# Narrow scores over three banks, value products in a bank of the transposed scores

## The edit

A third bank, psO, joins the two of the narrow scores in iterations where this batch and the one before are narrow (`deep`). Half a head (two query tiles) takes the next of the three, and TensorE issues in slot t the second half of head t + 1 and the first half of head t + 2. A narrow batch's group of value products no longer goes to psO but takes a turn in the order of the two psT banks, and ScalarE's copy follows it there. The group stands behind the slot's scores in TensorE's list, where it stood ahead of them and of the half slot's layers.

```diff
@@ -324,9 +324,16 @@
 
             return s_p_read[k] if ending(b, t, B) else s_f_read
 
-        def scores_at(t, wide):
-
-            return psS[t % 2][:] if wide else psS[t // 2][:, t % 2 * SN:(t % 2 + 1) * SN]
+        def deep(b, new, old):
+
+            return 0 < b < B and not new and not old
+
+        def scores_at(h, t, wide, three):
+
+            if wide:
+                return psS[t % 2][:]
+            bank = (psS + [psO])[(2 * h + t // 2) % 3] if three else psS[t // 2]
+            return bank[:, t % 2 * SN:(t % 2 + 1) * SN]
 
         EARLY = [
             (u_sb[:], u_prev.unsqueeze(0).to_broadcast([P, B])), (idx_i, indices), (idx_ok[:], index_ok),
@@ -501,6 +508,7 @@
         def _(pe):
             p_used = [Count(), Count()]
             f_used = Count()
+            readers = []
 
             def bank(k):
 
@@ -626,17 +634,37 @@
                                            start=(c == 0), stop=(c == C - 1))
                         mm.then_inc(s_v, 1)
 
-            def scores(b, h, t, wide):
+            def scores(b, h, t, wide, three):
 
                 if h % 4 == 0 and t == 0:
                     pe.wait_ge(s_stack[h // 4], (b + 1) * 32)
                 i = b * (H * T) + h * T + t
 
-                if wide or t % 2 == 0:
+                half = 2 * h + t // 2
+                if three and t % 2 == 0:
+                    pe.wait_ge(s_max, i - 4 if half >= 3 else b * (H * T))
+                    if half == 2:
+                        after(pe, s_oc, (b - 1) * G)
+                elif wide or t % 2 == 0:
                     after(pe, s_max, i - 1 if wide or h + t == 0 else i - 2)
                 n = S if wide else SN
-                pe.matmul(scores_at(t, wide), Qs[0:KR, h, t * P:(t + 1) * P], Ks[0:KR, h, 0:n], start=True, stop=True)\
+                pe.matmul(scores_at(h, t, wide, three), Qs[0:KR, h, t * P:(t + 1) * P], Ks[0:KR, h, 0:n], start=True, stop=True)\
                     .then_inc(s_scores, 1)
+
+            def turn(sem_, read):
+
+
+                if len(readers) > 1:
+                    after(pe, *readers[-2])
+                readers.append((sem_, read))
+                return psT[len(readers) % 2]
+
+            def begin(b, old):
+
+                readers.clear()
+                if 0 < b <= B:
+                    i = (b - 1) * (H * T) + 9 * T
+                    readers.extend([(s_exp, i - 1), (s_exp, i)] if old else [(s_exp, 0), (s_exp, i - 2), (s_exp, i)])
 
             def scores_t(b, h, k, wide):
 
@@ -645,10 +673,9 @@
                     pe.wait_ge(s_mrow, (b * G + h // 4 + 1) * 48)
                 if b == 0 and h == 0 and k == 0:
                     pe.wait_ge(s_ones, H // 4)
-                i = b * (H * T) + h * T + k
-                after(pe, s_exp, i - 1)
-                pe.matmul(psT[k % 2][:], Ks[:, h, k * P:(k + 1) * P], Qs[:, h, :], start=True, stop=True)\
-                    .then_inc(s_st, 1 if wide else 2)
+                each = 1 if wide else 2
+                pe.matmul(turn(s_exp, b * (H * T) + h * T + each * (k + 1))[:], Ks[:, h, k * P:(k + 1) * P], Qs[:, h, :],
+                          start=True, stop=True).then_inc(s_st, each)
 
             def output_pair(b, h, k):
 
@@ -668,12 +695,12 @@
 
 
                 pe.wait_ge(s_vc, 2 * b + 2)
-                after(pe, s_oc, b * G + g)
                 pe.wait_ge(s_wmul, b * H + 4 * g + 4)
+                dst = turn(s_oc, b * G + g + 1)
                 for k in range(TN):
                     for i in range(4):
                         h = 4 * g + i
-                        mm = pe.matmul(psO[HP * i:HP * i + DH + 1, :], V[:, b % 2, k, h, :], prob_at(h, k, False),
+                        mm = pe.matmul(dst[HP * i:HP * i + DH + 1, :], V[:, b % 2, k, h, :], prob_at(h, k, False),
                                        start=(k == 0), stop=(k == TN - 1))
                         if k == TN - 1:
                             mm.then_inc(s_pv, 1)
@@ -754,17 +781,22 @@
 
             def slots(b, new, old):
                 is_a, is_f = b < B, 0 < b <= B
+                three = deep(b, new, old)
+                begin(b, old)
                 for t in range(16):
                     if t == 0 and is_a:
                         for k in range(T // 2 if new else T):
-                            scores(b, 0, k, new)
+                            scores(b, 0, k, new, three)
+                        if three:
+                            for k in range(T // 2):
+                                scores(b, 1, k, new, three)
                     if b == 0 and t == 1:
                         counts_t()
                     for step in STEPS:
                         stage, k = step[0], int(step[1])
                         if stage == "S":
                             if is_a and new:
-                                scores(b, t, k, new)
+                                scores(b, t, k, new, three)
                         elif stage == "T":
                             if t >= LAG_T and is_a and (new or k < TN):
                                 scores_t(b, t - LAG_T, k, new)
@@ -776,10 +808,6 @@
                                 output_pair(b, h - 1, k)
                             if h < 0 and h % 2 and is_f and old:
                                 output_pair(b - 1, h - 1 + H, k)
-                    if t >= LAG_V and (t - LAG_V) % 4 == 3 and is_a and not new:
-                        output_group(b, (t - LAG_V) // 4)
-                    if t < LAG_V and (t - LAG_V) % 4 == 3 and is_f and not old:
-                        output_group(b - 1, (t - LAG_V + H) // 4)
                     if b == B and 3 <= t <= 8:
                         busy(2)
                     if t == 0 and is_f:
@@ -787,9 +815,19 @@
                     if t in (4, 8, 12) and is_a:
                         max_turned(b, t // 4 - 1)
                     layers(b, t - 0.5, B, first_layers, last_layer)
-                    if t < 15 and is_a:
+                    if t < 15 and three:
+                        for k in range(T // 2, T):
+                            scores(b, t + 1, k, new, three)
+                        if t < 14:
+                            for k in range(T // 2):
+                                scores(b, t + 2, k, new, three)
+                    elif t < 15 and is_a:
                         for k in range(T // 2 if new else T):
-                            scores(b, t + 1, k, new)
+                            scores(b, t + 1, k, new, three)
+                    if t >= LAG_V and (t - LAG_V) % 4 == 3 and is_a and not new:
+                        output_group(b, (t - LAG_V) // 4)
+                    if t < LAG_V and (t - LAG_V) % 4 == 3 and is_f and not old:
+                        output_group(b - 1, (t - LAG_V + H) // 4)
                     if t in (1, 5, 9) and is_f:
                         output_turned(b - 1, t // 4 + 1)
                     if b == B and t == 9:
@@ -828,6 +866,13 @@
 
         @block.scalar
         def _(act):
+            ring = Count()
+
+            def turn():
+
+                ring.n += 1
+                return psT[ring.n % 2]
+
             def exps(b, h, wide, before):
 
 
@@ -843,7 +888,7 @@
                 each = 1 if wide else 2
                 for k in range(T // each):
                     act.wait_ge(s_st, b * (H * T) + h * T + each * (k + 1))
-                    act.activation(prob_at(h, k, wide), psT[k % 2][:], ACT.Exp).then_inc(s_exp, each)
+                    act.activation(prob_at(h, k, wide), turn()[:], ACT.Exp).then_inc(s_exp, each)
 
             def load_mrow(b, g):
 
@@ -853,11 +898,11 @@
                     dst = Qs[KR + k:KR + k + 1, 4 * g:4 * g + 4, :].rearrange("o h s -> o (h s)")
                     act.dma_start(dst, nm_parts[:, k, :]).then_inc(s_mrow, 16)
 
-            def out_copy(b, g):
+            def out_copy(b, g, wide):
 
                 act.wait_ge(s_pv, b * H + 4 * g + 4)
                 after(act, s_oT, b * G + g)
-                act.copy(oT_sb[:], psO[:]).then_inc(s_oc, 1)
+                act.copy(oT_sb[:], (psO if wide else turn())[:]).then_inc(s_oc, 1)
 
             def squares(y, out, m, done):
 
@@ -1008,6 +1053,7 @@
 
             def slots(b, new, old):
                 is_a, is_f = b < B, 0 < b <= B
+                ring.n = (2 if old else 3) if is_f else 0
                 for t in range(16):
                     if b == 0 and t == 1:
                         counts_t_read()
@@ -1026,9 +1072,9 @@
                         neg_max(b, t // 4 - 1)
                     layers(b, t - 0.5, B, first_layers, last_layer)
                     if t == 12 and is_a:
-                        out_copy(b, 0)
+                        out_copy(b, 0, new)
                     if t in (0, 4, 8) and is_f:
-                        out_copy(b - 1, 1 + t // 4)
+                        out_copy(b - 1, 1 + t // 4, old)
                     layers(b, t, B, first_layers, last_layer)
 
             def count_copy(t):
@@ -1092,7 +1138,7 @@
```

(8 more changed lines are left out.)

## The program it belongs to

```python
x = x + _L0_cond_ref(x, ...)          # adapter and layer norm
x = x + _L1_cond_ref(x, ...)          # masked pooling
# _L2_cond_ref:
Q, K, V = (proj(Wq, bq), proj(Wk, bk), proj(Wv, bv))     # 16 heads of 16
lam = LAMBDA_MAX * jnp.exp(-ALPHA * u_prev.reshape(Bb))
use_sparse = lam >= SPARSE_THRESHOLD
scores = jnp.einsum('bhqd,bhkd->bhqk', Q, K) * scale
dense_out = jnp.einsum('bhqk,bhkd->bhqd', jax.nn.softmax(scores + bias, axis=-1), V)
Kg = K[:, :, idx]
Vg = V[:, :, idx]
s_scores = jnp.einsum('bhsd,bhskd->bhsk', Q, Kg) * scale
sparse_out = jnp.einsum('bhsk,bhskd->bhsd', jax.nn.softmax(s_scores, axis=-1), Vg)
out = jnp.where(use_sparse[:, None, None, None], sparse_out, dense_out)
x = x + (out @ Wo.T + bo)
x = x + _L3_cond_ref(x, ...)          # adapter and layer norm
```

## Baseline

| | |
|---|---|
| time, median of 3 runs | 873.19 us (871.96 to 881.54) |
| profiled execution, its own time | 870.38 us |
| its span | 868.2 us |
| granted TensorE clock, mean | 0.863 of full speed |
| TensorE matmul busy | 668.0 us (77%) |
| VectorE busy | 631.1 us (73%) |
| ScalarE busy | 385.9 us (44%) |
| GpSimd busy | 342.8 us (39%) |

### One profiled run, no edit

One profiled execution on the slowest core, in us unless ns is written; L12 is line 12 of the kernel. 1 busy time (PEld: TensorE's weight loads), 2 busy tenths in 40 slices (PEclk: granted clock), 3 DMA queues, 4 the chain that ended last, 5 costly groups with the idle time before them and its releaser, 6 DMA issues. The chain is left out here.

```text
span 868.2 us, 11933 instructions
## 1 busy us (share of the span) xinstructions
PE 668.0 (77%) x2983; PEld 323.2 (37%) x2983; DVE 631.1 (73%) x1808; ACT 385.9 (44%) x835; POOL 342.8 (39%) x496
## 2 busy tenths in 40 slices
PE   3699378769879887986685886888987896776774
PEld 1344244334444444443232322423444443423332
DVE  5788666798889779776975666776576957868544
ACT  1253334644464554466232344544355535535340
POOL 3315323534573565376230351413275107514121
PEclk9569769989989998999786698998798979878798
DMA  6205521542553345135501041421134214510102
GB/s 189 55 26 159 157 55 62 170 129 87 166 143 82 110 148 169 40 130 172 125 4 59 25 134 43 129 71 38 49 130 135 74 51 133 167 37 27 43 25 70
DMA packets 72952, 82.92 MB, mean 96 GB/s; under 512 B 12700, under 2 KB 64676, under 8 KB 72868
## 3 DMA queue, kind: packets, MB, share of 16 engines
q1 hardware_dynamic: 68260, 80.91, 31.8%
q10 hardware_dynamic: 4608, 1.08, 0.6%
HBM read 48.01 MB, written 33.55 MB: 94 GB/s over the span
## 5 line engine op out<-in xcount | busy, mean ns | idle before, releaser
L1105 DVE CUSTOM_DVE_ANT_0 psS<-psS,unlisted 128x256 f32<-128x256 f32 x448 | 176.4, 454 | 62.2 <-PE psS L638 51.5
L846 ACT ACTIVATE prob<-psT 128x512 f32<-128x512 f32 x288 | 156.7, 591 | 116.4 <-PE psT L650 107.1
L638 PE MATMUL psS<-Ks,Qs 96*128 96x256 bf16 (+1 forms) x512 | 108.1, 315 | 86.9 <-DVE mx L1105 79.1
L1118 DVE SCALAR_TENSOR_TENSOR prob<-prob,count_t 128x1024 f32<-128x1024 f32 x112 | 156.0, 1395 | 14.7 <-ACT prob L846 14.3
L650 PE MATMUL psT<-Qs,Ks 99*128 99x512 bf16 x288 | 98.2, 415 | 33.6 <-ACT prob L846 28.3
L1476 POOL CAST nm_parts<-nm 16x128 bf16<-16x128 f32 x32 | 15.0, 467 | 262.9 <-ACT nm L969 260.8
L638 PEld LDWEIGHTS psS<-Ks,Qs 96*128 96x128 bf16 x512 | 47.0, 103 | 156.5 <-DVE mx L1105 112.9
L1105 DVE DVE_READ_ACCUMULATOR2_ANT mx<- 128x1 f32 x512 | 71.3, 139 | 0.0
L676 PE MATMUL psO<-prob,V 128*17 128x512 f32 x448 | 61.2, 670 | 2.9 <-DVE prob L1118 2.9
L1105 DVE CUSTOM_DVE_ANT_0 psS<-psS,mask_a 128x512 f32<-128x512 f32 x64 | 43.3, 709 | 24.4 <-PE psS L638 22.3
L650 PEld LDWEIGHTS psT<-Qs,Ks 99*128 99x128 bf16 x288 | 26.6, 102 | 89.1 <-issue 58.2
(11 more groups left out here) (235 smaller groups left out, 1276.5 us busy)
## 6 DMA issues: line engine op xcount, KB each, us to landing
stacks<-parts SPq DMA_DIRECT2D x32, 384.0 KB, 3.3
Qs<-stacks SPq DMA_DIRECT2D x32, 384.0 KB, 4.2
Ks<-stacks SPq DMA_DIRECT2D x32, 384.0 KB, 5.3
stacks<-parts SPq DMA_DIRECT2D x32, 256.0 KB, 2.6
xin<-in_xt SPq DMA_DIRECT2D x8, 512.0 KB, 6.1
x_spill<-x SPq DMA_DIRECT2D x8, 512.0 KB, 3.1
stacks<-parts SPq DMA_DIRECT2D x32, 128.0 KB, 1.8
x<-x_spill SPq DMA_DIRECT2D x8, 512.0 KB, 4.0
```

Source lines behind the costliest of these rows:

```text
L638: pe.matmul(scores_at(t, wide), Qs[0:KR, h, t * P:(t + 1) * P], Ks[0:KR, h, 0:n], start=True, stop=True)\
L846: act.activation(prob_at(h, k, wide), psT[k % 2][:], ACT.Exp).then_inc(s_exp, each)
L1105: dve.tensor_tensor_reduce(s, s, mask[:, t, 0:n], 1.0, NEG, ALU.add, ALU.max, mx[:, (h // 4) % 2, h % 4, t:t + 1]).then_inc(s_max, 1)
L1118: dve.scalar_tensor_tensor(out=p, in0=p, scalar=-NEG, in1=by, op0=ALU.min, op1=ALU.mult).then_inc(s_wmul, 1)
```

## Expected

VectorE and TensorE were taken to bind the narrow batches in turn. 12 us off VectorE's waits, a third coming back as waits elsewhere, left 8 us: 873.2 - 8 = 865 us, range 850 to 878.

## On the chip

The edit cost 1.2% of the run time.

The changed kernel takes 882.98 us (median of 10 runs, 880.55 to 892.72), the kernel before 874.87 us on the same chip (10 runs, 867.08 to 881.54). The ratio is 1.0122, with a 95% interval of 1.0078 to 1.0167: slower, clear of the noise. The profiled execution took 881.24 us.

The account below looks back on a forecast made before the run.

Parts of the forecast that it names:

- the next transposed scores waiting for the group's copy: Narrow groups, slower case: the next transposed scores share the products' bank and need its copy; part of the 15 us loss.
- One slot in four was to gain by having the scores ahead of the products: Sixteen products, 1.91 us, go behind the scores; gain where VectorE waits, read at 266.60 us, where it idled 0.84 us.
- a third of the gain: Of 12 us off VectorE's waits, a third returns as waits elsewhere: TensorE lacks products to fill waits, gives layers' tiles later.
- The way to the other side: Slower case: products behind the wait for maxima in some 28 narrow groups; loss 15 us, 888 us.
- 14 groups passing on 1.9 us each: Slower case: half of some 28 narrow groups pass on their full 1.9 us; less 12 us saved, 15 us lost.
- Half a head of scores in hand: Five narrow batches: the next head's first two tiles are ready for VectorE; 19 waits shrink by at most 14 us.
- the forecast's windows: Five of eight batches, about 170 to 417 and 640 to 807 us; VectorE waits 23.9 us for scores there.
- TensorE was not to get further ahead: In each slot TensorE still needs the last maximum of the current head, so the change lets it run no further ahead.

## Looking back

### Why the prediction was wrong

The forecast was 865 us in a range of 850 to 878, 1% faster. Measured were 882.98 us beside 874.87 us, a ratio of 1.0122 (1.0078 to 1.0167), slower.

**Main cause.** The groups of value products were moved behind the scores in TensorE's list. That move alone, made to the kernel before, took 895.0 us beside 877.1 us (ratio 1.0256, 1.0188 to 1.0325). TensorE takes its list in order. At the early place the products often ran while TensorE would otherwise have waited for VectorE's maxima or for ScalarE. Behind the scores they run when the next layers' tiles are due, and in the slots looked at TensorE's clock fell where they no longer stand (below). In slot 8 of batch 2 of the changed kernel the transposes of x start 4.04 us behind the scores in place of 0.44 us, ScalarE idles 6.65 us, and VectorE then waits 3.58 us for the next scores in place of 0.63 us.

**Why undoing that move alone does not help.** Put back ahead, with all else as changed, the kernel took 897.2 us beside 878.8 us. Now the other move shows: the group takes a turn in the two banks of the transposed scores, and at the early place its bank was filled a moment before, so it waits for ScalarE to read it. That turn alone, without the third bank and the later place, cost 2.0% (894.0 us beside 878.8 us, ratio 1.0202, 1.0075 to 1.0328), and the kernel before with only this wait added, 25.7 us in sum, took 882.1 us beside 877.1 us (ratio 1.0144, 1.0074 to 1.0214). Behind the scores the wait is mostly over when the group comes (3.3 us are left in batches 1 to 3), and the products late and in the shared banks, with two score banks, cost 2.1% (1.0099 to 1.0329), no more than either alone. So each of the two places has one of the two costs. What the forecast named, the next transposed scores waiting for the group's copy, does happen in the changed kernel, 8.7 us in 16 waits, but the products late in their own bank, where it can't happen, were no faster (1.0256). The Trainium skill, Perfetto Trace Analysis, section Optimizing Tensor Performance, under Matmuls, advises that independent matmul groups rotate through banks, so that the read-out of one overlaps the next group's matmuls. In this kernel the rotation gained nothing at the early place: with two banks and a third user the turn came to a bank still unread, and the group waited.

**One slot in four was to gain by having the scores ahead of the products.** This step failed. The one place it was read from was a slot where VectorE did wait, 0.84 us, for scores. It was not the rule. In the kernel before, 25 groups have scores behind them in their slot. Between the group and those scores TensorE still waits for maxima in 10 slots and for ScalarE alone in 8 more. Only 7 have neither wait, that one among them. Where TensorE still waits behind the products, they held nothing back. The forecast said that moving them would give back a third of the gain; it took all of it and more. The way to the other side that it named, products behind the wait for maxima, at 888 us, is closest to what happened. Its price was an assumption, 14 groups passing on 1.9 us each: in slot 8 of batch 2 the slot grew by 3.78 us, and batches 6 and 7 show no loss.

**A term that the sum left at nothing: the turn.** The forecast's sum had no term for the group's own wait in the shared banks, and it cost 1.4 to 2.0% at the early place. The banks' order shows it before any run: two transposed tiles, then the group, so the group's bank is the first tile's.

**Half a head of scores in hand was to take up to 14 us off VectorE's waits.** This was over-sized. In the five batches where the third bank acts, VectorE waited 26.4 us for scores before (the forecast's windows, a little off the batches, gave 23.9) and 34.5 us in the changed kernel. Between kernels that differ only in the third bank the profiles show 37.3 us with two banks and 30.8 us with three when the products are early, and 38.5 and 34.5 us when they are late: 4 to 7 us less. The measured times of the early pair are 894.0 us with two banks and 897.2 us with three, on one chip: no gain is seen. Of the late pair, two banks are at 1.0214 and three at 1.0122 of the kernel before, with intervals that overlap; whether the third bank is worth something there stays open.

**TensorE was not to get further ahead.** Its last wait in a slot is indeed the same, yet its waits for maxima fell from 57.1 to 31.6 us in these batches. Most of that is not the third bank: with two score banks they are 37.2 us with the products late and shared, and 40.2 us with the turn alone. TensorE came later to its waits, and both of these kernels are slower than the one before, so less waiting was no gain.

**The clock** was not in the sum. In slot 8 of batch 1, where the products no longer stand, TensorE waits 2.02 us for maxima, until 207.06 us in the changed kernel and 211.77 us with the later place alone, and the clock is at 1.2 GHz from 206.0 and from 212.1 us. The same sixteen products then take 3.62 and 3.08 us in place of 1.91 us. The share of the clock has a bound. With the later place alone, the timed runs were at 1.2 GHz for 279 us on average and the seven compared runs of the kernel before on the same chip for 250 us (both worked out from the span and the granted clock of each run), and their mean times lie 22.6 us apart (895.0 and 872.4 us). If work at half the clock takes twice as long, the 29.5 us more explain at most 14.8 of the 22.6 us; by this estimate at least a third of the loss is delay. The Trainium skill, TensorE: Matmul & The Clock Gate, section on HAM oscillation, puts the penalty of throttled time at half of it. The products here nearly agree, with 1.91 against up to 3.62 us. The turn is not paid by the clock: with the turn alone the runs were at 1.2 GHz for 254 us and those before for 255 us, and with the wait alone for 237 and 250 us. Making the same products at both places raised the clock but added 53 us of work, and its ratio was 1.0215, so how the rest of the later place's cost divides between clock and delay was not settled.

### What to carry to other kernels

In an engine that takes its list in order, work that is ready early is worth most just ahead of a wait; before moving it behind, look at every slot that has it and not at one, and ask what will then stand in its way. Before a group is given a turn in another's banks, write down who used each bank last at that point and when its reader is done. When two parts of a change each hide the other's cost, undoing one proves nothing: do each alone on the old kernel as well.

### What the hardware showed that was not expected

The clock varies from run to run of one kernel, and the time goes with it: the kernel before had 866.18 us at a granted clock of 0.866 and 878.54 us at 0.846 on the same chip. That is more than the changed kernel's profile differs from the one before (0.858 and 0.863), so a difference in clock between two single profiles shows little. Over six and ten runs on one chip a mere change of order did lower it: 0.837 to 0.852 with the products late in their own bank, 0.845 to 0.862 before, with means of 0.844 and 0.854. One more run of the kernel before on that chip took 1085.79 us at a granted clock of 0.543; nothing here shows why. A high clock is no sign of a fast kernel either: the changed kernel with its products made twice had the highest clock of all profiles (0.878) and the longest span (908.7 us).
